# Two LSTMs on one core: one transpose of 256 columns per half instead of 192 and 64, and one set of products behind a wait

## The chip, the cores and the metric

The kernel runs on one core of a Trainium2 chip. The metric is the device time of one execution in microseconds; the median of the runs is given.

## The reference

x has 4 sequences of 1024 time steps with 512 features. Four stages each add their result to x: a sparsifying mask, an LSTM, a gated linear scan, and a second LSTM. Only the two LSTMs matter here:

```python
def step(carry, xw_t):                 # xw_t = x_t @ Wx + b, 4*512 columns
    prev_h, prev_c = carry
    a = xw_t + prev_h @ Wh
    i = jax.nn.sigmoid(a[:, :Hdim])
    f = jax.nn.sigmoid(a[:, Hdim:2 * Hdim])
    o = jax.nn.sigmoid(a[:, 2 * Hdim:3 * Hdim])
    g = jnp.tanh(a[:, 3 * Hdim:])
    next_c = f * prev_c + i * g
    next_h = o * jnp.tanh(next_c)
    return ((next_h, next_c), next_h)
x = x + _L1_cond_ref(x, cond_1024, L1_cond_Wx, L1_cond_Wh, L1_cond_b)
...
x = x + _L3_cond_ref(x, cond_1024, L3_cond_Wx, L3_cond_Wh, L3_cond_b)
```

With a batch of 4, Hdim = 512 and 1024 steps, each step needs the h of the step before.

## The kernel before

`program` runs five stages in turn: `load_and_sparsify`, `lstm` for the first LSTM (tiles named `p_...`), `gated_scan`, `lstm` for the second (tiles named `q_...`), `store`. The first LSTM also does part of the gated stage's work beside its steps (`Z` on TensorE, `gate` on ScalarE, `ratios` on VectorE, an SP queue of DMAs). All engines run their own instruction lists and meet by semaphores.

**Halves.** The 512 units are four chunks of 128. `first` holds chunks 0 and 1, `second` chunks 2 and 3. Each half has its own PSUM banks of gates: `PA0`, `PA1` and `PB0`, `PB1`, one used by the current four steps (v) and the other filled ahead with bias and x products. The gates of a half are 256 columns (8 blocks of 32): 192 for three of the gates (g, i, f; the 6 blocks called `gif`) and 64 for o.

**TensorE in a step** (`a_round` in the tensor block). `h_product` is one set: four products (one per 32 rows of the array) of one chunk k of h, high or low part of the weight, into one half. In order: wait for `h_a` (h of the first half from the step before); four sets of the first half with chunks 0 and 1; `in_between`, the first `BETWEEN` sets of the second half with chunks 0 and 1; wait for `h_b`; four sets of the first half with chunks 2 and 3, which set `gates_a`; `rest` (what `in_between` left) and four sets of the second half, which set `gates_b`; then four sets of x products (16 products) for later steps.

**VectorE in a step** (`a_round` in the vector block, the order written by hand): transposes of the first half's gates in 32 by 32 blocks from PSUM into `GT` (L749 gif, L750 o; both recorded at L692), the addition of h's high and low parts (`both_parts`, L697) into `PREA`, the second half's gif transpose (L754), `multiply` of the first half (i*g and f*c, L700), one addition for the first half's o and the second half's gif into `PREB` (L758, 32 elements), `new_c` of the first half (L703), the second half's o transpose (L761) and its addition into `PREA` (L763, 8 elements), then `whole_h` (L710) and `high_h` (L713) of the first half, `multiply` of the second, `low_h` (L718) of the first, which sets `h_a`, `new_c` of the second half, and `whole_h`, `high_h` and `low_h` of the second half, which sets `h_b`.

**ScalarE in a step**: tanh of the first half's three gates (L584, after `pre_a`), sigmoid of its o (L587, after `pre_b`), tanh of its c (L589, after `c_a`), tanh of the second half's gates (L590), sigmoid of its o (L593, after `preo_b`), tanh of its c (L595, after `c_b`). Sigmoids of i and f are taken as tanh of half the value.

**GpSimd** adds h to x and splits the next x in two parts, once in four steps.

Of the kernel before, what the change touches and what calls it, by code (L numbers as in the profile page):

```python
# [16 lines left out]
ALU = mybir.AluOpType  # L17
# [3 lines left out]
B, T, D = 4, 1024, 512  # L21
P = 128
NC = D // P
Q = 32
# [7 lines left out]
XCOLS = T * B  # L32
V = 4
VB = V * B
BETWEEN = 3
SUMS = NC * B
PREP = 6
XTAIL = 2 * UB
NF = NC // 2
# [10 lines left out]
GA = NG // 2  # L50
# [202 lines left out]
def lstm(nc, m, tag, x_all, weights, wh, b, wh_there, front=None):  # L253
# [9 lines left out]
    with ExitStack() as ctx:  # L263
        s = Sems(nc, ctx, tag, "bias biasd biasp exponent usual sxb xh xscaled xhi xw sq root prep zero br0 ones amaxk amax amaxall cond dbl hi lo "
                               "gates_a tr_a pre_a g_a pr_a c_a tc_a hi_a h_a "
                               "gates_b tr_b to_b pre_b preo_b g_b pr_b c_b tc_b hi_b h_b xadd "
                               + " ".join(f"wh{k}" for k in range(wh_there, NC))
                               + (" z chunk0 chunk1 chunk2 fic gsum rec ci ninfo stored tw cw next" if front else ""))
        sbt = lambda n, shape, dt=F32: ctx.enter_context(nc.sbuf_tensor(tag + n, shape, dt))
        pst = lambda n: ctx.enter_context(nc.psum_tensor(tag + n, [P, 512], F32))  # L270
        M = NF * B
# [20 lines left out]
        class Half:  # L292


            def __init__(self, name, chunk):
                at = 0 if chunk == 0 else GA
                self.ks = range(chunk, chunk + NF)
                self.chunks = slice(chunk, chunk + NF)
                self.cols = slice(chunk * B, (chunk + NF) * B)
                self.banks = [pst(f"P{name}{i}") for i in range(2)]  # L300
                self.at, self.gif, self.o = at, (at, at + 3 * NF), (at + 3 * NF, at + 4 * NF)
                pre, state = pst("PRE" + name), sbt("GB" + name, [P, 6 * M])

                self.pre_gif, self.pre_o = (pre[:, 0:3 * M], None) if chunk == 0 else (pre[:, M:4 * M], None)
                self.pre = pre

                blocks = state[:].rearrange("p (n m) -> p n m", m=M)
                self.tanhs = state[:].rearrange("p (n two m) -> p n two m", two=2, m=M)[:, :, 0, :]
                self.i_f, self.g_c, self.c = self.tanhs[:, 1:3, :], blocks[:, 0:2, :], blocks[:, 1, :]
                self.products = sbt("PR" + name, [P, 2, M])[:]  # L310
                self.tanh_c = tanhs_c[:, chunk * B:(chunk + NF) * B]
                self.sig_o = sbt("SIGO" + name, [P, M])
# [3 lines left out]
        if front:  # L316
            Z = pst("Z")
            FIC, GS, NORM = sbt("FIC", [P, 3, AB]), sbt("GS", [P, AB]), sbt("NORM", [P, 2, AB])
            turned = first.banks[1:] + second.banks[1:] + [first.pre, second.pre, tanhs_c, Z]
        assert first.o[1] == second.gif[0]  # L320
        first.pre_o, pre_o_and_gif, o_and_gif = second.pre[:, 0:M], second.pre[:, 0:4 * M], (first.o[0], second.gif[1])
        second.pre_o = first.pre[:, 3 * M:4 * M]
        wx_sb, stage, w16, wx16, junk = weights
        xt = x_all[:, 0:NC * XCOLS].rearrange("p (c n) -> p c n", c=NC)

# [216 lines left out]
        def _(act):  # L542
# [31 lines left out]
            def steps(scale, half_scale):  # L574
                nc.scalar.activation(one_sig[:], m.eps[:], ACT.Sigmoid)

                def gate(w, f, c):
                    return nc.scalar.activation(FIC[:, w], Z[:, w * AB:(w + 1) * AB], f, bias=m.bias2[:, w, bass.ds(c, 1)])

                def a_round(r, c=None, block=None):  # L580
                    for u in range(U):
                        now = act.snap(r * U + (u + 1))
                        act.wait_ge(s["pre_a"], now)
                        nc.scalar.activation(first.tanhs, first.pre_gif.rearrange("p (n m) -> p n m", n=3), ACT.Tanh,  # L584
                                             scale=half_scale).then_inc(s["g_a"], 1)
                        act.wait_ge(s["pre_b"], now)
                        nc.scalar.activation(first.sig_o[:], first.pre_o, ACT.Sigmoid, scale=scale)  # L587
                        act.wait_ge(s["c_a"], now)
                        nc.scalar.activation(first.tanh_c, first.c, ACT.Tanh, scale=0.5).then_inc(s["tc_a"], 1)  # L589
                        nc.scalar.activation(second.tanhs, second.pre_gif.rearrange("p (n m) -> p n m", n=3), ACT.Tanh,  # L590
                                             scale=half_scale).then_inc(s["g_b"], 1)
                        act.wait_ge(s["preo_b"], now)
                        nc.scalar.activation(second.sig_o[:], second.pre_o, ACT.Sigmoid, scale=scale)  # L593
                        act.wait_ge(s["c_b"], now)
                        nc.scalar.activation(second.tanh_c, second.c, ACT.Tanh, scale=0.5).then_inc(s["tc_b"], 1)  # L595
                        if c is not None and u == V - 1:
                            act.wait_ge(s["z"], act.snap(r - (AHEAD - 1)))
                            gate(0, ACT.Sigmoid, c)
                            gate(1, ACT.Sigmoid, c).then_inc(s["fic"], 1)
                        if c is not None and u == V:  # L600
                            gate(2, ACT.Identity, c).then_inc(s["fic"], 1)

                all_rounds(act, a_round)
# [9 lines left out]
        def _(dve):  # L613
# [73 lines left out]
            nc.vector.memset(H[:, 0, 0:NF], 0.0).then_inc(s["h_a"], 1)  # L687
            nc.vector.memset(H[:, 0, NF:], 0.0).then_inc(s["h_b"], 1)

            def transposed(half, v, cols):  # L690
                lo, hi = cols
                return nc.vector.transpose(GT[:, lo:hi, :].rearrange("p g n -> p (g n)"), half.banks[v][:, (lo - half.at) * Q:(hi - half.at) * Q])  # L692

            def both_parts(dst, u, cols):
                lo, hi = cols
                at = 2 * B * u
                return nc.vector.tensor_tensor(by_unit(dst), GT[:, lo:hi, at:at + B], GT[:, lo:hi, at + B:at + 2 * B], ALU.add)  # L697

            def multiply(half):
                return nc.vector.scalar_tensor_tensor(half.products, half.i_f, 1.0, half.g_c, ALU.add, ALU.mult)  # L700
# [39 lines left out]
            def a_round(r, c=None, block=None):  # L740
                for v in range(2):
                    for u in range(V):
                        now = dve.snap(r * U + (v * V + u + 1))
                        if u == 0:
                            dve.wait_ge(s["xadd"], dve.snap(r * 2 + (v + 1)))
                        if c is not None and v == 1:
                            ratios(r, u)
                        dve.wait_ge(s["gates_a"], now)
                        transposed(first, v, first.gif).then_inc(s["tr_a"], 1)  # L749
                        transposed(first, v, first.o)  # L750
                        dve.wait_ge(s["tr_a"], now)
                        both_parts(first.pre_gif, u, first.gif).then_inc(s["pre_a"], 1)
                        dve.wait_ge(s["gates_b"], now)
                        transposed(second, v, second.gif).then_inc(s["tr_b"], 1)  # L754
                        dve.wait_ge(s["g_a"], now)
                        multiply(first).then_inc(s["pr_a"], 1)
                        dve.wait_ge(s["tr_b"], now)
                        both_parts(pre_o_and_gif, u, o_and_gif).then_inc(s["pre_b"], 1)  # L758
                        dve.wait_ge(s["pr_a"], now)
                        new_c(first).then_inc(s["c_a"], 1)  # L760
                        transposed(second, v, second.o).then_inc(s["to_b"], 1)  # L761
                        dve.wait_ge(s["to_b"], now)
                        both_parts(second.pre_o, u, second.o).then_inc(s["preo_b"], 1)  # L763
                        dve.wait_ge(s["tc_a"], now)
                        whole_h(first, v, u)
                        high_h(first, u).then_inc(s["hi_a"], 1)
                        dve.wait_ge(s["g_b"], now)
                        multiply(second).then_inc(s["pr_b"], 1)
                        dve.wait_ge(s["hi_a"], now)
                        low_h(first, v, u).then_inc(s["h_a"], 1)  # L770
                        dve.wait_ge(s["pr_b"], now)
                        new_c(second).then_inc(s["c_b"], 1)
                        dve.wait_ge(s["tc_b"], now)
                        whole_h(second, v, u)
                        high_h(second, u).then_inc(s["hi_b"], 1)
                        dve.wait_ge(s["hi_b"], now)
                        low_h(second, v, u).then_inc(s["h_b"], 1)
                if c is not None:
                    ratios(r, V)
# [270 lines left out]
```

## Time and profile before

| | us |
|---|---|
| median of 3 runs | 7597.12 |
| lowest, highest | 7595.23, 7598.28 |
| the profiled execution | 7595.71 |
| its span | 7593.9 |

| engine | busy us | share of the span |
|---|---|---|
| TensorE, products (PE) | 5466.1 | 72% |
| TensorE, weight loads (PEld) | 4380.9 | 58% |
| VectorE (DVE) | 5604.1 | 74% |
| ScalarE (ACT) | 2249.0 | 30% |
| GpSimd (POOL) | 758.9 | 10% |

The spans of the two LSTMs are the two long even stretches; the first runs from about 200 to 3700 us and the second from about 4100 to 7500 us. The mean granted TensorE clock is 0.97 of full speed. Durations in a row reach from an instruction's start to the end of its writes, and instructions of one engine overlap: the next starts before the one before has ended. What counts in a queue is therefore the distance from start to start. Ends of TensorE's products are modelled.

### The profile page before, as it was taken

The numbers are of one execution on the slowest core, as the hardware profiler recorded it, in microseconds if no ns is written. First come the engines' busy times: TensorE is split into PE (matmuls) and PEld (weight loads), VectorE is DVE, ScalarE is ACT, GpSimd is POOL, SyncE is SP. The second block draws the span as 40 slices with busy tenths as digits, with TensorE's granted clock in tenths as the row PEclk, the third lists the DMA queues.
The fourth block names the chain that finished last, engine by engine and source line by source line (L and its number), as shares of the span: only waits on it lengthen the run. The fifth ranks groups of instructions, "written<-read, shape, count | busy, mean of one in ns | idle before, by whom it ended". The sixth has DMA issues, their size and how long they took to land. (4 is left out here: it accounts for less than half of the span.)

```text
span 7593.9 us, 410522 instructions
## 1 busy us (share of the span) xinstructions
PE 5466.1 (72%) x171584; PEld 4380.9 (58%) x171584; DVE 5604.1 (74%) x36104; ACT 2249.0 (30%) x12975; POOL 758.9 (10%) x2112
## 2 busy tenths in 40 slices
PE   1688888888888888888705777777777777767776
PEld 1566666666666666666604555555555555555555
DVE  8777777777777777777796666766666666666666
ACT  5322222322232222222343222222222222222222
POOL 4100000000000000000001000000000000000000
PEclk5999999999999999999959999999999999999999
DMA  3011111111111111111220000000000000000001
GB/s 105 11 33 34 34 34 33 33 30 34 34 34 33 34 30 34 34 34 34 81 74 1 0 0 0 0 0 0 0 0 0 0 0 0 0 0 0 0 0 44
DMA packets 263704, 167.32 MB, mean 22 GB/s; under 512 B 14192, under 2 KB 252912, under 8 KB 262640
## 3 DMA queue, kind: packets, MB, share of 16 engines
q1 hardware_dynamic: 263664, 166.82, 7.2%
q8 instruction: 21, 0.34, 0.0%
q14 instruction: 19, 0.16, 0.0%
HBM read 44.60 MB, written 24.64 MB: 9 GB/s over the span
## 5 line engine op out<-in xcount | busy, mean ns | idle before, releaser
L455 PE MATMUL q_PA<-scratch,q_H 128*8 128x256 f16 (+1 forms) x32768 | 1258.1, 274 | 1057.4 <-DVE q_H L718 1057.4
L455 PE MATMUL p_PA<-scratch,p_H 128*8 128x256 f16 (+1 forms) x32768 | 1258.5, 274 | 642.1 <-DVE p_H L718 635.6
L455 PEld LDWEIGHTS q_PA<-scratch,q_H 128*8 128x8 f16 (+1 forms) x32768 | 647.1, 90 | 1486.6 <-DVE q_H L718 1345.3
L455 PE MATMUL p_PB<-scratch,p_H 128*8 128x256 f16 (+1 forms) x32768 | 1249.9, 273 | 0.0
L455 PE MATMUL q_PB<-scratch,q_H 128*8 128x256 f16 (+1 forms) x32768 | 1249.4, 273 | 0.0
L455 PEld LDWEIGHTS p_PA<-scratch,p_H 128*8 128x8 f16 (+1 forms) x32768 | 646.4, 90 | 1027.4 <-DVE p_H L718 882.6
L692 DVE STREAM_TRANSPOSE q_GT<-q_PA 128x192 f32<-128x192 f32 (+1 forms) x2048 | 526.3, 295 | 744.8 <-PE q_PA L455 744.8
L692 DVE STREAM_TRANSPOSE p_GT<-p_PA 128x192 f32<-128x192 f32 (+1 forms) x2048 | 518.1, 291 | 494.7 <-PE p_PA L455 494.7
L455 PEld LDWEIGHTS p_PB<-scratch,p_H 128*8 128x8 f16 (+1 forms) x32768 | 833.3, 92 | 61.4
L455 PEld LDWEIGHTS q_PB<-scratch,q_H 128*8 128x8 f16 (+1 forms) x32768 | 833.4, 92 | 61.0
L584 ACT ACTIVATE q_GBA<-q_PREA 128x24 f32<-128x24 f32 x1024 | 194.7, 190 | 1896.7 <-DVE q_PREA L697 1896.7
L584 ACT ACTIVATE p_GBA<-p_PREA 128x24 f32<-128x24 f32 x1024 | 194.7, 190 | 1780.9 <-DVE p_PREA L697 1780.9
L692 DVE STREAM_TRANSPOSE p_GT<-p_PB 128x192 f32<-128x192 f32 (+1 forms) x2048 | 639.2, 312 | 0.5 <-PE p_PB L455 0.5
L692 DVE STREAM_TRANSPOSE q_GT<-q_PB 128x192 f32<-128x192 f32 (+1 forms) x2048 | 638.9, 312 | 0.0
L534 PE MATMUL p_Z<-xa,xb 128*128 x2976 | 463.8, 292 | 0.0
L534 PEld LDWEIGHTS p_Z<-xa,xb 128*128 128x128 f32 x2976 | 369.3, 190 | 104.8 <-issue 104.8
L433 POOL TENSOR_TENSOR xa<-xa,p_HH 128x64 f32 x256 | 94.2, 368 | 3147.2 <-DVE p_H L718 3147.2
L433 POOL TENSOR_TENSOR xb<-xb,q_HH 128x64 f32 x256 | 81.8, 320 | 3163.1 <-DVE q_H L718 3163.1
L697 DVE TENSOR_TENSOR p_PREA<-p_GT 128x24 f32<-128x24 f32 (+1 forms) x2048 | 369.2, 180 | 34.9
L697 DVE TENSOR_TENSOR q_PREA<-q_GT 128x24 f32<-128x24 f32 (+1 forms) x2048 | 366.8, 179 | 34.9
L718 DVE SCALAR_TENSOR_TENSOR q_H<-q_HH,q_H 128x8 f16<-128x8 f32 x2048 | 341.9, 167 | 35.4
L718 DVE SCALAR_TENSOR_TENSOR p_H<-p_HH,p_H 128x8 f16<-128x8 f32 x2048 | 341.5, 167 | 35.4
(243 smaller groups left out, 9320.3 us busy)
## 6 DMA issues: line engine op xcount, KB each, us to landing
xb<-scratch SPq DMA_DIRECT2D x372, 256.0 KB, 2.9
kept<-p_NORM SPq DMA_DIRECT2D x124, 128.0 KB, 1.9
scratch<-in_x_dram SPq DMA_DIRECT2D x8, 1024.0 KB, 5.6
out_dram<-xa SPq DMA_DIRECT2D x16, 512.0 KB, 6.1
scratch<-kept SPq DMA_DIRECT2D x4, 1984.0 KB, 7.9
xb<-kept SPq DMA_DIRECT2D x3, 1984.0 KB, 21.4
xb<-in_L_cond_Wx_dram SPq DMA_DIRECT2D x8, 384.0 KB, 5.8
xb<-in_L_cond_Wh_dram SPq DMA_DIRECT2D x8, 384.0 KB, 5.6
```

Source lines behind the costliest of these rows:

```text
L433: nc.gpsimd.tensor_tensor(here, here, HH[:, v].rearrange("p u (c b) -> p c u b", b=B), ALU.add).then_inc(s["xadd"], 1)
L455: last = nc.tensor.matmul(half.banks[buf][Q * j:Q * j + rows, 0:GA * Q], H[:, u, k, 0:rows], w16[:, part, k, j, half_cols(half)], start=False,
L534: last = nc.tensor.matmul(Z[:, w * AB:(w + 1) * AB], front.chunk(w)[:, k, :], xt[:, k, bass.ds(block * AB - AB, AB)], start=(k == 0), stop ...
L584: nc.scalar.activation(first.tanhs, first.pre_gif.rearrange("p (n m) -> p n m", n=3), ACT.Tanh, scale=half_scale).then_inc(s["g_a"], 1)
L692: return nc.vector.transpose(GT[:, lo:hi, :].rearrange("p g n -> p (g n)"), half.banks[v][:, (lo - half.at) * Q:(hi - half.at) * Q])
L697: return nc.vector.tensor_tensor(by_unit(dst), GT[:, lo:hi, at:at + B], GT[:, lo:hi, at + B:at + 2 * B], ALU.add)
L718: return nc.vector.scalar_tensor_tensor(nxt[:, :, B:2 * B], by_unit(HH[:, v, u, half.cols]), H_SCALE, nxt[:, :, 0:B], ALU.mult, ALU.subtract)
```

## The change

The transpose of a half takes all 256 columns in one instruction, and one addition of 32 elements follows it, into the half's own `PRE` bank. This replaces, for the first half, the transposes of 192 and 64 columns; for the second half, the transposes of 192 and 64; and the three additions (24, 32 and 8 elements) become two of 32. The semaphores `to_b` and `preo_b` go. On ScalarE the sigmoid of the first half's o follows its tanh with no further wait; the wait for `pre_b` moves behind the tanh of the first half's c. `BETWEEN` goes from 3 to 2, so one set of four products of the second half runs behind the wait for `h_b`, after the first half's sets, instead of ahead of it. Both LSTMs use the same code. The core of the diff:

```diff
-BETWEEN = 3
+BETWEEN = 2
...
-                self.at, self.gif, self.o = at, (at, at + 3 * NF), (at + 3 * NF, at + 4 * NF)
-                pre, state = pst("PRE" + name), sbt("GB" + name, [P, 6 * M])
-
-                self.pre_gif, self.pre_o = (pre[:, 0:3 * M], None) if chunk == 0 else (pre[:, M:4 * M], None)
-                self.pre = pre
+                self.at = at
+                self.pre, state = pst("PRE" + name), sbt("GB" + name, [P, 6 * M])
+                self.pre_gif, self.pre_o = self.pre[:, 0:3 * M], self.pre[:, 3 * M:4 * M]
...
-        first.pre_o, pre_o_and_gif, o_and_gif = second.pre[:, 0:M], second.pre[:, 0:4 * M], (first.o[0], second.gif[1])
-        second.pre_o = first.pre[:, 3 * M:4 * M]
...
                         nc.scalar.activation(first.tanhs, first.pre_gif.rearrange("p (n m) -> p n m", n=3), ACT.Tanh,
                                              scale=half_scale).then_inc(s["g_a"], 1)
-                        act.wait_ge(s["pre_b"], now)
                         nc.scalar.activation(first.sig_o[:], first.pre_o, ACT.Sigmoid, scale=scale)
                         act.wait_ge(s["c_a"], now)
                         nc.scalar.activation(first.tanh_c, first.c, ACT.Tanh, scale=0.5).then_inc(s["tc_a"], 1)
+                        act.wait_ge(s["pre_b"], now)
                         nc.scalar.activation(second.tanhs, second.pre_gif.rearrange("p (n m) -> p n m", n=3), ACT.Tanh,
                                              scale=half_scale).then_inc(s["g_b"], 1)
-                        act.wait_ge(s["preo_b"], now)
                         nc.scalar.activation(second.sig_o[:], second.pre_o, ACT.Sigmoid, scale=scale)
...
-            def transposed(half, v, cols):
-                lo, hi = cols
-                return nc.vector.transpose(GT[:, lo:hi, :].rearrange("p g n -> p (g n)"), half.banks[v][:, (lo - half.at) * Q:(hi - half.at) * Q])
-
-            def both_parts(dst, u, cols):
-                lo, hi = cols
+            def transposed(half, v):
+                return nc.vector.transpose(GT[:, half.at:half.at + GA, :].rearrange("p g n -> p (g n)"), half.banks[v][:, 0:GA * Q])
+
+            def both_parts(half, u):
                 at = 2 * B * u
-                return nc.vector.tensor_tensor(by_unit(dst), GT[:, lo:hi, at:at + B], GT[:, lo:hi, at + B:at + 2 * B], ALU.add)
+                return nc.vector.tensor_tensor(by_unit(half.pre[:, 0:4 * M]), GT[:, half.at:half.at + GA, at:at + B],
+                                               GT[:, half.at:half.at + GA, at + B:at + 2 * B], ALU.add)
...
                         dve.wait_ge(s["gates_a"], now)
-                        transposed(first, v, first.gif).then_inc(s["tr_a"], 1)
-                        transposed(first, v, first.o)
+                        transposed(first, v).then_inc(s["tr_a"], 1)
                         dve.wait_ge(s["tr_a"], now)
-                        both_parts(first.pre_gif, u, first.gif).then_inc(s["pre_a"], 1)
+                        both_parts(first, u).then_inc(s["pre_a"], 1)
                         dve.wait_ge(s["gates_b"], now)
-                        transposed(second, v, second.gif).then_inc(s["tr_b"], 1)
+                        transposed(second, v).then_inc(s["tr_b"], 1)
                         dve.wait_ge(s["g_a"], now)
                         multiply(first).then_inc(s["pr_a"], 1)
                         dve.wait_ge(s["tr_b"], now)
-                        both_parts(pre_o_and_gif, u, o_and_gif).then_inc(s["pre_b"], 1)
+                        both_parts(second, u).then_inc(s["pre_b"], 1)
                         dve.wait_ge(s["pr_a"], now)
                         new_c(first).then_inc(s["c_a"], 1)
-                        transposed(second, v, second.o).then_inc(s["to_b"], 1)
-                        dve.wait_ge(s["to_b"], now)
-                        both_parts(second.pre_o, u, second.o).then_inc(s["preo_b"], 1)
                         dve.wait_ge(s["tc_a"], now)
                         whole_h(first, v, u)
```

## Rows read from the trace of the kernel before

**Rows 1.** The page, groups: line, engine, operation, out<-in, count | busy, mean ns | idle.

```profile
L692 DVE STREAM_TRANSPOSE q_GT<-q_PA 128x192 f32<-128x192 f32 (+1 forms) x2048 | 526.3, 295 | 744.8 <-PE q_PA L455 744.8
```

**Rows 2.** Groups by shape, 5000 to 7000 us; the last, 1000 to 3000 us.

```profile
L692 DVE STREAM_TRANSPOSE q_GT<-q_PA 128x192 f32<-128x192 f32 x580 | 222.2, 383 | 419.4 <-PE q_PA L455 419.4
L692 DVE STREAM_TRANSPOSE q_GT<-q_PB 128x192 f32<-128x192 f32 x579 | 220.9, 382 | 0.0
L692 DVE STREAM_TRANSPOSE q_GT<-q_PB 128x64 f32<-128x64 f32 x579 | 140.4, 242 | 0.0
L692 DVE STREAM_TRANSPOSE q_GT<-q_PA 128x64 f32<-128x64 f32 x579 | 119.8, 207 | 0.0
L692 DVE STREAM_TRANSPOSE p_GT<-p_PB 128x64 f32<-128x64 f32 x577 | 139.8, 242 | 0.0
```

**Rows 3.** Stretches: length, busy time of PE, PEld, DVE, ACT, POOL, clock, DMA.

```profile
5000.00:6000.00 1000.00, 700.12 (x23720) 556.89 (x23708) 700.12 (x4927) 265.17 (x1739) 87.62 (x288) 1.00 0.00 0
```

**Rows 4.** VectorE and ScalarE, one step in order of time: start, us taken, instruction.

```profile
6000.55 0.17 DVE L718 SCALAR_TENSOR_TENSOR q_H<-q_HH,q_H 128x8 f16<-128x8 f32 x1
...
6001.44 0.52 DVE L692 STREAM_TRANSPOSE q_GT<-q_PA 128x192 f32<-128x192 f32 x2 [0.73 <-PE q_PA L455]
...
6001.88 0.17 DVE L697 TENSOR_TENSOR q_PREA<-q_GT 128x24 f32<-128x24 f32 x1
6001.99 0.38 DVE L692 STREAM_TRANSPOSE q_GT<-q_PB 128x192 f32<-128x192 f32 x1
6002.09 0.19 ACT L584 ACTIVATE q_GBA<-q_PREA 128x24 f32<-128x24 f32 x1 [1.84 <-DVE q_PREA L697]
6002.31 0.17 DVE L700 SCALAR_TENSOR_TENSOR q_PRA<-q_GBA 128x16 f32<-128x16 f32 x1
6002.41 0.20 DVE L697 TENSOR_TENSOR q_PREB<-q_GT 128x32 f32<-128x32 f32 x1
6002.52 0.16 DVE L703 SCALAR_TENSOR_TENSOR q_GBA<-q_PRA 128x8 f32<-128x8 f32 x1
6002.60 0.24 DVE L692 STREAM_TRANSPOSE q_GT<-q_PB 128x64 f32<-128x64 f32 x1
...
6002.72 0.18 ACT L589 ACTIVATE q_TC<-q_GBA 128x8 f32<-128x8 f32 x1
6002.83 0.17 ACT L590 ACTIVATE q_GBB<-q_PREB 128x24 f32<-128x24 f32 x1
6002.88 0.18 DVE L697 TENSOR_TENSOR q_PREA<-q_GT 128x8 f32<-128x8 f32 x1
6002.96 0.16 DVE L710 TENSOR_TENSOR q_HH<-q_SIGOA,q_TC 128x8 f32<-128x8 f32 x1
...
6003.11 0.17 DVE L700 SCALAR_TENSOR_TENSOR q_PRB<-q_GBB 128x16 f32<-128x16 f32 x1
6003.22 0.17 DVE L718 SCALAR_TENSOR_TENSOR q_H<-q_HH,q_H 128x8 f16<-128x8 f32 x1
6003.31 0.17 DVE L703 SCALAR_TENSOR_TENSOR q_GBB<-q_PRB 128x8 f32<-128x8 f32 x1
...
6003.51 0.18 ACT L595 ACTIVATE q_TC<-q_GBB 128x8 f32<-128x8 f32 x1 [0.24 <-DVE q_GBB L703]
6003.72 0.16 DVE L710 TENSOR_TENSOR q_HH<-q_SIGOB,q_TC 128x8 f32<-128x8 f32 x1 [0.25 <-ACT q_TC L595]
...
6003.99 0.17 DVE L718 SCALAR_TENSOR_TENSOR q_H<-q_HH,q_H 128x8 f16<-128x8 f32 x1
```

**Rows 5.** TensorE's products in the same step, in order of time.

```profile
6000.45 0.50 PE L455 MATMUL q_PB<-scratch,q_H 128*32 128x256 f16 x12
...
6000.78 0.61 PE L455 MATMUL q_PA<-scratch,q_H 128*32 128x256 f16 x16
...
6001.22 0.72 PE L455 MATMUL q_PB<-scratch,q_H 128*32 128x256 f16 x20
...
6003.45 0.61 PE L455 MATMUL q_PA<-scratch,q_H 128*8 128x256 f16 x16 [1.07 <-DVE q_H L718]
```

## The prediction: what the change does to the time

> **What bounds the kernel now.** I read the page's groups first: 2048 transposes of the first half's gates in the second LSTM, two a step, are its 1024 steps [rows 1], and the first LSTM runs as many in the same code. Then the groups of instructions in two quiet stretches: 579 steps in 2000 us of the second LSTM, 577 in 2000 us of the first, so 3.454 and 3.466 us a step [rows 2]; 2048 steps make about 7.09 of the 7.59 ms. The stretch table shows VectorE and TensorE each 70% busy in the second LSTM at full clock, so neither is simply full [rows 3]. The step's own order of time settles it [rows 4, 5]: every step is one loop of waits. In what follows a time is a start, counted from the start of the first half's transpose at 6001.44, set to 0, in hundredths as the trace gives them; I call the first and second half of the units A and B, and the 24 or 32 element addition "the add".
>
> The loop runs: A transposed (0; the row's two transposes last 0.52 together), add of A 0.44, B's large transpose 0.55, ScalarE's tanh of A's gates 0.65, A's products 0.87, add of B 0.97, new c of A 1.08, tanh of that c on ScalarE 1.28, h of A 1.52, B's products 1.67, A's low part 1.78, new c of B 1.87, tanh 2.07, h of B 2.28 [rows 4]. B's low part ends the loop: it ended at 6000.72, TensorE takes its next set of A at 6000.78, and the transposes of A begin 0.66 after that [rows 4, 5]. VectorE's idle time before A's transpose, 419.4 us in 580 waits (0.72 each), is this stretch of TensorE [rows 2]. The other idle stretch, 0.25 ahead of h of B, is ScalarE's tanh [rows 4].
>
> Between new c of A (1.08) and h of A (1.52) lies the point that matters. VectorE looks busy there: it does B's small transpose (1.16) and its add (1.44). But ScalarE needs this time too: its tanh of c starts 0.20 after new c starts, and the same tanh of B shows that h starts 0.21 after that [rows 4]. So 0.41 of the 0.44 is latency through ScalarE, and the two small instructions of B lie under it at nearly no cost.
>
> **The change part by part.**
>
> *A's transpose.* 192 columns and 64 columns become 256. B's two forms give 382 and 242 ns [rows 2], so 140 ns for 128 columns, or 70 ns for 64: 256 columns should take 452 ns. A's own pair gives 383 and 207 [rows 2], which is 88 ns for 64 and 471 in all. Bounds: no shorter than the 383 of 192 columns, no longer than the pair's 0.52 end to end [rows 4]. I take 452, because B's small transpose had to wait for nothing queued just ahead of it in the same bank. An instruction that needs a finished one starts 0.04 behind its end (B's small transpose ends at 1.16 + 0.24 = 1.40, its add starts at 1.44 [rows 4]). So the add of A starts at 0.49 instead of 0.44: +0.05 (bounds -0.02 to +0.12). Its 32 elements instead of 24 cost 0.20 against 0.17 [rows 4], +0.03 for ScalarE, which now waits for o's part too. In exchange A's sigmoid of o no longer waits for B's add; but tanh of c starts 0.20 after new c starts in A and in B alike, so the sigmoid ahead of it held nothing up, and nothing is gained.
>
> *One set of B behind the wait.* TensorE did 16 products of A and 12 of B between h of A and h of B. A set of 16 takes 0.44 (6000.78 to 6001.22), so four take 0.11; the 12 begin at 6000.45 and end their issue 0.33 later, at 6000.78, exactly where the next set of A starts, 0.06 after h of B was written [rows 4, 5]. After the change TensorE is ready 0.11 early and idles; A's products start no earlier than h of B allows, so A's gates gain at most the 0.01 between this 0.06 and the 0.05 that the start after h of A shows (6003.22 + 0.17 to 6003.45 is 0.06 too, so I take nothing). B's gates come four products later, +0.11, as everything behind the wait is queued in order. Is B's transpose waiting for them? Modelled ends say so: A's products end at 6001.39 and A's transpose starts 0.05 later; B's 20 end at 6001.94, and B's transpose starts 0.05 later, at 6001.99 [rows 4, 5]. No idle is recorded because VectorE's add, pipelined, is still in its last part. I take B's gates as binding: B's transpose starts at 0.66. If they are not, it starts behind the add, at 0.49 + 0.11 = 0.60; if they arrive by less, between these.
>
> *B's transpose and the chain to new c of A.* A's products follow B's transpose in VectorE's queue, 0.32 after it for 192 columns, so 0.39 for 256: 1.05 against 0.87. (ScalarE's tanh would allow 0.49 + 0.43 + 0.03 = 0.95.) The add of B needs the whole transpose: 0.66 + 0.45 + 0.04 = 1.15, and 0.10 behind the products is 1.15 as well; it was 0.97. New c of A follows 0.11 behind, and it needs the products' end, 1.05 + 0.18 + 0.04: 1.27 against 1.08, **+0.19**.
>
> *What was hidden under ScalarE.* B's small transpose and its add disappear. They took 0.36 of VectorE's queue (1.16 to 1.52), but 0.41 of the 0.44 remains as latency, so only 0.03 comes back: h of A starts at 1.27 + 0.41 = 1.68, **+0.16**. The freed VectorE time becomes idle time ahead of h of A.
>
> *Late part.* ScalarE's tanh of B's gates follows that of c 0.11 behind; its new place for the wait for B's add costs nothing, since that add is long done, and nothing else is queued behind it but B's sigmoid. B's products could start at 1.47 + 0.11 + 0.22 = 1.80 and do at 1.83. Everything from h of A to h of B then keeps its distances, so the gap of 0.77 between the two low parts stays, and with it TensorE's window of 28, now 24, products. The loop is longer by the same 0.16.
>
> *Sum.* +0.16 us in each of 2048 steps is 328 us. The first LSTM runs the same chain beside its other work: 12 ns more a step than the second shows how little that work adds [rows 2], and VectorE still has its wait for A's gates to put it into. On the profiled execution's 7595.71 us this gives 7923; the median of the runs shown, 7597.12, is within 1.5 us of it. No DMA, and none of GpSimd's work, is moved.
>
> On this the Trainium skill speaks the other way (Perfetto Trace Analysis, Optimizing Scalar/DVE Operations): larger operations help an engine that is saturated, as each instruction has an overhead of about 60 ns on SBUF and 125 ns on PSUM. An estimate from that page, two PSUM instructions and one SBUF instruction fewer, is 310 ns a step, or 635 us less. The stretch table's 70% and the two idle stretches say that VectorE isn't saturated [rows 3, 4]; the same section says that breaking up instructions can end a bubble elsewhere.
>
> **The rivals.**
>
> *B's gates don't bind.* If the moved set is hidden, B's transpose starts at 0.60, new c of A at 1.21, h of A at 1.62: +0.10 a step, 205 us, 7801. For it: the trace records no idle time ahead of B's transpose. Against it: the two ends that agree to 0.05.
>
> *The large transpose is dearer.* If 256 columns take the pair's 0.52, the add of A starts at 0.56, B's transpose at 0.67, its add at 1.23, new c of A at 1.34: +0.23, 471 us, 8067. For it: A's pair, which gives a steeper price than B's. Against it: one instruction saves a start.
>
> *Faster: VectorE's queue sets the step.* Then only starts in its queue count: B's small transpose and its add (0.36) and A's small transpose (0.13: 0.44 less the 0.52 - 0.21 at which it starts) go, and two times 0.07 for the columns and 0.02 for wider adds come back: -0.33 a step, -676 us, 6920. This needs h of A not to wait for tanh of c. What decides is new c of A: the step is shorter only if this comes less than 0.03 later than now, and that asks for the 64 added columns to cost nothing and B's gates to come unmoved. If both hold (add of A 0.42, B's transpose 0.55, products 0.87, new c 1.08) the 0.03 alone is left, -61 us, 7535, and this is the form in which I believe it most. Against it: ScalarE's 0.41, seen in every step in its other half as well, and the difference between 382 and 242 ns.
>
> *No change.* The same with less than half of the columns' price (0.03 for 64 instead of 0.07) and unmoved gates: the add of A at 0.44, B's transpose at 0.55, products 0.90, new c at 1.11, h of A at 1.52. 7596.
>
> **How the numbers follow.** Forecast (B's gates bind, 0.16 give or take 0.03, so 7860 to 7985): 0.60. B's gates don't bind, or only in part: 0.22. The dearer transpose: 0.10. Faster: 0.05. No change: 0.03. A measurement of this kernel tells 0.2%, some 15 us, from no change. Range: 7780 takes in the unbound gates with a little less for the columns; 8030 takes in the forecast's upper side (88 ns for 64 columns gives up to +0.18, 7964) and half of the way on to the dearer transpose. Faster 0.05, same 0.03, slower 0.92.
>
> **What would show it.** Right: one transpose of A of about 0.45; the add of A 0.49 behind its start; B's transpose 0.66 behind it; new c of A near 1.27; recorded idle time on VectorE ahead of h of A, released by ScalarE's tanh, about 0.25 as in B; steps of 3.61 us; TensorE with some 0.1 more idle time ahead of h of B's products. Wrong: no such idle time (VectorE's queue was the bound), B's transpose at 0.60 or less (gates hidden), or a transpose of 256 columns outside 0.40 to 0.50.

## The result and the profile after

The changed kernel takes 7852.41 us (7852.05 to 7854.38), beside 7597.7 us for the kernel before in the same comparison: 1.0335 times as long, 95% interval 1.0317 to 1.0353. That is 255 us more, 0.124 us for each of 2048 steps; 7923 was forecast, and the range was 7780 to 8030. The profiled execution took 7852.18 us with a span of 7850.3.

The groups by shape from 5000 to 7000 us answer to [rows 2]: group, count | busy us, mean ns | idle us before it and what ended it.

```profile
L685 DVE STREAM_TRANSPOSE q_GT<-q_PA 128x256 f32<-128x256 f32 x559 | 251.9, 451 | 403.4 <-PE q_PA L450 403.4
L685 DVE STREAM_TRANSPOSE q_GT<-q_PB 128x256 f32<-128x256 f32 x559 | 251.6, 450 | 0.0
L703 DVE TENSOR_TENSOR q_HH<-q_SIGOA,q_TC 128x8 f32<-128x8 f32 x558 | 91.0, 163 | 137.6 <-ACT q_TC L583 137.6
L703 DVE TENSOR_TENSOR q_HH<-q_SIGOB,q_TC 128x8 f32<-128x8 f32 x559 | 90.9, 163 | 137.3 <-ACT q_TC L589 137.3
```

Now 559 steps fit into 2000 us, 3.578 us each; it was 579, 3.454 us. The transpose of 256 columns takes 451 ns; 452 was worked out from the two old shapes. The third row shows what is new: VectorE had no recorded idle time ahead of h of the first half in the kernel before, and now it sits idle there for 137.6 us in 558 steps, 0.25 each, until ScalarE's tanh of c ends, just as it does in the second half (the fourth row).

The table of stretches answers to [rows 3] (length, busy time of PE, PEld, DVE, ACT, POOL, clock, DMA):

```profile
5000.00:6000.00 1000.00, 706.73 (x22916) 538.35 (x22912) 641.43 (x3909) 221.62 (x1674) 85.67 (x280) 1.00 0.00 0
```

VectorE's busy time fell from 700 to 641 us in 1000 us of the second LSTM, which is 2.30 us a step instead of 2.42: VectorE has less to do, and the step became longer all the same. The clock is full in both.

One step in order of time, after, answers to [rows 4, 5]: start, us taken, instruction. The PE and PEld rows at its end are TensorE's part of the step that follows.

```profile
6000.12 0.45 DVE L685 STREAM_TRANSPOSE q_GT<-q_PA 128x256 f32<-128x256 f32 x1 [0.73 <-PE q_PA L450]
6000.60 0.20 DVE L689 TENSOR_TENSOR q_PREA<-q_GT 128x32 f32<-128x32 f32 x1
6000.77 0.45 DVE L685 STREAM_TRANSPOSE q_GT<-q_PB 128x256 f32<-128x256 f32 x1
6001.15 0.13 DVE L693 SCALAR_TENSOR_TENSOR q_PRA<-q_GBA 128x16 f32<-128x16 f32 x1
6001.26 0.20 DVE L689 TENSOR_TENSOR q_PREB<-q_GT 128x32 f32<-128x32 f32 x1
6001.37 0.16 DVE L696 SCALAR_TENSOR_TENSOR q_GBA<-q_PRA 128x8 f32<-128x8 f32 x1
6001.56 0.18 ACT L583 ACTIVATE q_TC<-q_GBA 128x8 f32<-128x8 f32 x1 [0.47 <-DVE q_GBA L696]
6001.78 0.16 DVE L703 TENSOR_TENSOR q_HH<-q_SIGOA,q_TC 128x8 f32<-128x8 f32 x1 [0.25 <-ACT q_TC L583]
6002.05 0.17 DVE L711 SCALAR_TENSOR_TENSOR q_H<-q_HH,q_H 128x8 f16<-128x8 f32 x1
...
6002.54 0.16 DVE L703 TENSOR_TENSOR q_HH<-q_SIGOB,q_TC 128x8 f32<-128x8 f32 x1 [0.24 <-ACT q_TC L589]
6002.70 0.39 PE L450 MATMUL q_PB<-scratch,q_H 128*8 128x256 f16 x8
6003.03 0.32 PEld L450 LDWEIGHTS q_PA<-scratch,q_H 128*8 128x8 f16 x16 [0.23 <-DVE q_H L711]
6003.47 0.83 PE L450 MATMUL q_PB<-scratch,q_H 128*8 128x256 f16 x24
```

From the first half's transpose as 0, with A and B for the halves as in the prediction:

| start of | before | forecast | after |
|---|---|---|---|
| add of A | 0.44 | 0.49 | 0.48 |
| transpose of B | 0.55 | 0.66 | 0.65 |
| products of A | 0.87 | 1.05 | 1.03 |
| add of B | 0.97 | 1.15 | 1.14 |
| new c of A | 1.08 | 1.27 | 1.25 |
| tanh of c of A | 1.28 | 1.47 | 1.44 |
| h of A | 1.52 | 1.68 | 1.66 |
| low part of A | 1.78 | 1.94 | 1.93 |
| h of B | 2.28 | 2.44 | 2.42 |

The PE rows at the end show the moved set: 8 products of B ahead of the wait for B's h, 24 behind it. TensorE's weight loads (PEld) now record 0.23 of waiting for B's h ahead of A's second products; the kernel before recorded none there.

### The profile page after: what moved, and what is told of

The parts are those of the page before. It is cut to its first block and busy times, and to the rows that moved or that the text cites. A ratio compares the mean times of both kernels' runs of the same rounds, so it can differ in the third digit from the quotient of the medians.

```text
span 7850.3 us, 404378 instructions
## 1 busy us (share of the span) xinstructions
PE 5689.0 (72%) x171584; PEld 4385.6 (56%) x171584; DVE 5358.1 (68%) x29960; ACT 1998.8 (25%) x12975; POOL 760.4 (10%) x2112
## 5 line engine op out<-in xcount | busy, mean ns | idle before, releaser
L685 DVE STREAM_TRANSPOSE q_GT<-q_PA 128x256 f32<-128x256 f32 x1024 | 461.3, 451 | 743.5 <-PE q_PA L450 743.5
L685 DVE STREAM_TRANSPOSE p_GT<-p_PA 128x256 f32<-128x256 f32 x1024 | 453.4, 443 | 494.4 <-PE p_PA L450 494.4
L685 DVE STREAM_TRANSPOSE q_GT<-q_PB 128x256 f32<-128x256 f32 x1024 | 460.9, 450 | 0.0
L685 DVE STREAM_TRANSPOSE p_GT<-p_PB 128x256 f32<-128x256 f32 x1024 | 459.4, 449 | 0.0
L703 DVE TENSOR_TENSOR p_HH<-p_SIGOA,p_TC 128x8 f32<-128x8 f32 x1024 | 167.1, 163 | 252.4 <-ACT p_TC L583 252.4
L703 DVE TENSOR_TENSOR q_HH<-q_SIGOA,q_TC 128x8 f32<-128x8 f32 x1024 | 167.0, 163 | 252.5 <-ACT q_TC L583 252.5
```

Of the source, the lines that this page charges most:

```text
L685: return nc.vector.transpose(GT[:, half.at:half.at + GA, :].rearrange("p g n -> p (g n)"), half.banks[v][:, 0:GA * Q])
L703: return nc.vector.tensor_tensor(HH[:, v, u, half.cols], half.sig_o[:], half.tanh_c, ALU.mult)
```

## The experiments

**BETWEEN back at 3 in the changed kernel.**

```diff
-BETWEEN = 2
+BETWEEN = 3
```

> The changed kernel with BETWEEN back at 3; the merged transposes and additions stay. Theory (the moved set makes the second half's gates late): in the changed kernel the second half's transpose starts 0.655 us behind the first half's; the addition starts at 0.485 and would let it start about 0.11 later, at 0.595. With the set back ahead of the wait it starts there, and everything behind it comes 0.06 us earlier: 2048 x 0.06 = 123 us less than 7852, so 7725 to 7740. Rival (the set was hidden and VectorE's queue sets 0.655): 7852, no change.

Measured: 7724.58 us, 1.0171 [1.0154, 1.0188] of the kernel before, at the lower end of what was expected. In its order of time B's transpose starts 0.59 behind A's instead of 0.65:

```profile
6002.39 0.45 DVE L685 STREAM_TRANSPOSE q_GT<-q_PA 128x256 f32<-128x256 f32 x1 [0.72 <-PE q_PA L450]
...
6002.98 0.44 DVE L685 STREAM_TRANSPOSE q_GT<-q_PB 128x256 f32<-128x256 f32 x1
6003.57 0.16 DVE L696 SCALAR_TENSOR_TENSOR q_GBA<-q_PRA 128x8 f32<-128x8 f32 x1
6003.98 0.16 DVE L703 TENSOR_TENSOR q_HH<-q_SIGOA,q_TC 128x8 f32<-128x8 f32 x1 [0.25 <-ACT q_TC L583]
```

So the moved set wasn't hidden: it costs 128 us (7852.41 - 7724.58), half of the loss. The merged instructions alone cost the other half: 130 us, or 1.7%, over the 7594.72 of the kernel before beside this run.

**The moved set alone.** The kernel before with

```diff
-BETWEEN = 3
+BETWEEN = 2
```

> The kernel before with BETWEEN at 2 and nothing else changed. Theory: the second half's gates come four products, 0.11 us, later; its transpose moves from 0.55 to 0.65 behind the first half's, and the products, the additions, new c and h of the first half move by the same, as nothing in between has slack: 2048 x 0.107 = 219 us more, about 7815. Rival (hidden under the first half's transposes and addition): 7598. A rival that the set ahead of the wait kept the first half's gates back would make it faster than 7598.

Measured: 7774.2 us, 1.0236 [1.0219, 1.0253]; 179 us more than the 7594.72 beside it, less than the 219 expected. The groups by shape (5000 to 7000 us) now have recorded idle time of VectorE ahead of B's transpose, 22.1 us or 0.04 a step, of which [rows 2] had none. The row names no releaser; the edit moved nothing but the set:

```profile
L692 DVE STREAM_TRANSPOSE q_GT<-q_PA 128x192 f32<-128x192 f32 x565 | 216.6, 383 | 408.0 <-PE q_PA L455 408.0
L692 DVE STREAM_TRANSPOSE q_GT<-q_PB 128x192 f32<-128x192 f32 x564 | 215.9, 383 | 22.1
```

In the step at 6000.66 B's transpose starts 0.66 behind A's, 0.11 late as expected, and h of A 1.62 behind it, 0.10 late. The mean step, 3.54 us (565 in 2000) against 3.454, grew by less, 0.086; the rest of the difference is told at the end of this section, with GpSimd.

**The first half merged alone, with an added wait.** Of the changed lines:

```diff
-                        transposed(first, v, first.gif).then_inc(s["tr_a"], 1)
-                        transposed(first, v, first.o)
+                        transposed(first, v, whole_first).then_inc(s["tr_a"], 1)
...
-                        both_parts(pre_o_and_gif, u, o_and_gif).then_inc(s["pre_b"], 1)
+                        both_parts(second.pre_gif, u, second.gif).then_inc(s["pre_b"], 1)
...
+                        dve.wait_ge(s["so_a"], now)
                         dve.wait_ge(s["to_b"], now)
                         both_parts(second.pre_o, u, second.o).then_inc(s["preo_b"], 1)
```

The wait for `so_a`, ScalarE's sigmoid of the first half's o, keeps two engines out of one PSUM bank.

> The kernel before with only the first half's two transposes merged to 256 columns and one addition of 32 elements for it; the second half keeps its two transposes and has additions of 24 and 8 elements; BETWEEN stays 3. Theory: the first addition starts 0.047 us later (0.485 against 0.438), the second half's transpose at 0.593 against 0.546, and all behind it by 0.047: 2048 x 0.047 = 96 us more, 7680 to 7695; if GpSimd's work no longer meets the addition, some 14 us less. Rival (fewer instructions in VectorE's queue shorten the step by the 0.13 us that the small transpose took from start to start): about 7330.

Measured: 7876.56 us, 1.0371 [1.0354, 1.0389], far more than either the theory or its rival. Its order of time:

```profile
6001.61 0.45 DVE L692 STREAM_TRANSPOSE q_GT<-q_PA 128x256 f32<-128x256 f32 x1 [0.72 <-PE q_PA L455]
...
6002.76 0.17 DVE L703 SCALAR_TENSOR_TENSOR q_GBA<-q_PRA 128x8 f32<-128x8 f32 x1
6002.85 0.24 DVE L692 STREAM_TRANSPOSE q_GT<-q_PB 128x64 f32<-128x64 f32 x1
6003.19 0.18 DVE L697 TENSOR_TENSOR q_PREA<-q_GT 128x8 f32<-128x8 f32 x1
6003.28 0.15 DVE L710 TENSOR_TENSOR q_HH<-q_SIGOA,q_TC 128x8 f32<-128x8 f32 x1
```

The expectation missed two things. New c of A is 1.15 behind A's transpose, 0.07 late: with B's transpose left at 192 columns the chain through ScalarE's tanh is the later one, and the add of 32 elements puts its 0.03 on top of the 0.05 of the longer transpose. And B's small add starts 0.34 behind its transpose instead of 0.28, with h of A right behind it. What this instruction has more than in the kernel before is the second wait, though the sigmoid that it asks for had ended long before (started at 6002.41, took 0.17); the next run tests that.

**The same without the added wait.** The second half's o gets a tile of its own in SBUF, so `so_a` goes:

```diff
-        second.pre_o = first.pre[:, 4 * M:5 * M]
+        second.pre_o = sbt("PREOB", [P, M])[:]
...
-                        dve.wait_ge(s["so_a"], now)
                         dve.wait_ge(s["to_b"], now)
```

> As the run before with only the first half merged, but without its extra wait: the second half's o goes to a tile of its own in SBUF, so no wait for ScalarE's sigmoid stands ahead of its addition. In that run new c came 0.075 later than before (0.047 for the longer transpose and 0.03 for the wider addition on the way to ScalarE's tanh), and the small addition started 0.34 behind its transpose instead of 0.28. Theory (the added wait was the 0.06): 0.075 to 0.08 a step less 14 us for GpSimd's meeting: 7735 to 7750. Rival (the merged transpose itself costs all of it): 7876.

Measured: 7723.67 us, 1.0178 [1.0163, 1.0194], 135 us more than the 7588.81 beside it, a little below the range expected. The small add is back at 0.28 behind its transpose (6003.89 and 6004.17 in its order of time) and h of A starts 1.59 behind A's transpose:

```profile
6002.66 0.45 DVE L692 STREAM_TRANSPOSE q_GT<-q_PA 128x256 f32<-128x256 f32 x1 [0.73 <-PE q_PA L455]
...
6003.81 0.17 DVE L703 SCALAR_TENSOR_TENSOR q_GBA<-q_PRA 128x8 f32<-128x8 f32 x1
6003.89 0.24 DVE L692 STREAM_TRANSPOSE q_GT<-q_PB 128x64 f32<-128x64 f32 x1
6004.17 0.17 DVE L697 TENSOR_TENSOR q_PREOB<-q_GT 128x8 f32<-128x8 f32 x1
6004.25 0.15 DVE L710 TENSOR_TENSOR q_HH<-q_SIGOA,q_TC 128x8 f32<-128x8 f32 x1
```

So the added wait was the 0.06: in the kernel before the same addition, with one wait, goes to PSUM and starts 0.28 behind its transpose too [rows 4], so the other tile isn't the reason. And merging A's transposes costs as much by itself (135 us) as merging both (130 us: 7724.58 less 7594.72).

**The second half merged alone.** The first half keeps its two transposes; one addition of 40 elements takes its o and all of B:

```diff
-                        transposed(second, v, second.gif).then_inc(s["tr_b"], 1)
+                        transposed(second, v, whole_second).then_inc(s["tr_b"], 1)
...
-                        both_parts(pre_o_and_gif, u, o_and_gif).then_inc(s["pre_b"], 1)
+                        both_parts(pre_o_and_second, u, o_and_second).then_inc(s["pre_b"], 1)
...
-                        transposed(second, v, second.o).then_inc(s["to_b"], 1)
-                        dve.wait_ge(s["to_b"], now)
-                        both_parts(second.pre_o, u, second.o).then_inc(s["preo_b"], 1)
```

> The kernel before with only the second half's two transposes merged to 256 columns; one addition of 40 elements takes the first half's o and all of the second half; the first half keeps its transposes of 192 and 64 and its addition of 24; BETWEEN stays 3. Theory: the second half's transpose starts as before at 0.546, the addition behind it at 1.03 instead of 0.965, new c of the first half at about 1.15 instead of 1.075; from there 0.406 to h of the first half through ScalarE, 1.555 instead of 1.52, as the two small instructions that lay there cost only 0.04 of their 0.36: +0.035 to 0.04 a step, 70 to 82 us more, about 7670 to 7680. Rival (VectorE's queue sets the step): 0.36 less 0.07 for the columns and 0.02 for the wider addition, 0.27 a step, 553 us less, about 7045.

Measured: 7664.92 us, 1.0093 [1.0077, 1.011], 70 us more, the low end of what the theory has. VectorE's queue has two instructions a step fewer:

```profile
6002.67 0.52 DVE L691 STREAM_TRANSPOSE q_GT<-q_PA 128x192 f32<-128x192 f32 x2 [0.72 <-PE q_PA L455]
6003.22 0.45 DVE L691 STREAM_TRANSPOSE q_GT<-q_PB 128x256 f32<-128x256 f32 x1
6003.82 0.16 DVE L702 SCALAR_TENSOR_TENSOR q_GBA<-q_PRA 128x8 f32<-128x8 f32 x1
6004.22 0.16 DVE L709 TENSOR_TENSOR q_HH<-q_SIGOA,q_TC 128x8 f32<-128x8 f32 x1 [0.25 <-ACT q_TC L589]
```

New c of A starts at 1.15 instead of 1.08, h of A at 1.55 instead of 1.52, with VectorE idle for 0.25 between them. From new c to h of A it is 0.40 instead of 0.44: 0.04 is all that the removal of the small transpose and its addition gives back of their 0.36.

**The gap filled again.** The changed kernel, with the two removed kinds of instruction put back at their old place on data that nobody reads:

```diff
                         new_c(first).then_inc(s["c_a"], 1)
+                        nc.vector.transpose(SPARE[:].rearrange("p g n -> p (g n)"), second.banks[v][:, 3 * NF * Q:GA * Q]).then_inc(s["to_b"], 1)
+                        dve.wait_ge(s["to_b"], now)
+                        nc.vector.tensor_tensor(by_unit(SPARE2[:]), SPARE[:, :, 2 * B * u:2 * B * u + B],
+                                                SPARE[:, :, 2 * B * u + B:2 * B * u + 2 * B], ALU.add)
```

> The changed kernel with the two small VectorE instructions put back behind new c of the first half, on data that nobody reads: a transpose of 64 columns of the second half's gates into a spare tile and an addition of 8 elements from it into another. Theory (they lie under ScalarE's tanh): new c at 1.249, the transpose at 1.334, the addition 0.276 behind, h of the first half at 1.69 to 1.70 instead of 1.655: 0.04 a step, 80 us more than 7852, about 7930. Rival (VectorE's queue sets the step): 0.36 a step, 737 us more, about 8590.

Measured: 7895.41 us, 1.0405 [1.0389, 1.0421]. By the ratios (1.0405 less 1.0335 of some 7590) that is 53 us over the changed kernel, 0.026 a step (43 us by the two times, which have different runs of the kernel before beside them), for two instructions that take 0.36 of the queue:

```profile
6002.13 0.16 DVE L697 SCALAR_TENSOR_TENSOR q_GBA<-q_PRA 128x8 f32<-128x8 f32 x1
6002.20 0.24 DVE L754 STREAM_TRANSPOSE q_SPARE<-q_PB 128x64 f32<-128x64 f32 x1
...
6002.48 0.17 DVE L756 TENSOR_TENSOR q_SPARE<-q_SPARE 128x8 f32<-128x8 f32 x1
6002.56 0.15 DVE L704 TENSOR_TENSOR q_HH<-q_SIGOA,q_TC 128x8 f32<-128x8 f32 x1
```

From new c to h of A it is 0.43 here, against 0.41 in the changed kernel. That is less than the 0.04 expected: what the change took away was all but free.

**GpSimd's work moved, in the kernel before.** Starts of the same instruction in successive steps show one step of eight of some 3.55 us in the second LSTM of the kernel before, the others 3.43 to 3.46; in the second LSTM of the changed kernel there is no such step (3.57 to 3.59). The order of time of the kernel before, around such a step (first four rows) and around one where the same work of GpSimd is harmless (last three):

```profile
6018.63 0.52 DVE L692 STREAM_TRANSPOSE q_GT<-q_PA 128x192 f32<-128x192 f32 x2 [0.72 <-PE q_PA L455]
6018.96 0.32 POOL L397 TENSOR_TENSOR q_XH<-xb,q_SXB 128x64 f16<-128x64 f32 x1
6019.07 0.27 DVE L697 TENSOR_TENSOR q_PREA<-q_GT 128x24 f32<-128x24 f32 x1
6022.18 0.51 DVE L692 STREAM_TRANSPOSE q_GT<-q_PA 128x192 f32<-128x192 f32 x2 [0.72 <-PE q_PA L455]
...
6032.49 0.52 DVE L692 STREAM_TRANSPOSE q_GT<-q_PA 128x192 f32<-128x192 f32 x2 [0.72 <-PE q_PA L455]
6032.58 0.32 POOL L397 TENSOR_TENSOR q_XH<-xb,q_SXB 128x64 f16<-128x64 f32 x1
6032.93 0.17 DVE L697 TENSOR_TENSOR q_PREA<-q_GT 128x24 f32<-128x24 f32 x1
```

Where GpSimd's product starts 0.11 ahead of the add of A, the two overlap, that add takes 0.27 instead of 0.17 and the step 3.55 us (6018.63 to 6022.18); where it starts 0.35 ahead, it has ended (6032.90) when the add starts, and nothing happens.

Two other kernels have the same meeting without a longer step. The kernel before with `BETWEEN` at 2:

```profile
6018.69 0.32 POOL L397 TENSOR_TENSOR q_XH<-xb,q_SXB 128x64 f16<-128x64 f32 x1
6018.80 0.26 DVE L697 TENSOR_TENSOR q_PREA<-q_GT 128x24 f32<-128x24 f32 x1
6019.01 0.38 DVE L692 STREAM_TRANSPOSE q_GT<-q_PB 128x192 f32<-128x192 f32 x1
```

and the changed kernel:

```profile
6018.35 0.32 POOL L392 TENSOR_TENSOR q_XH<-xb,q_SXB 128x64 f16<-128x64 f32 x1
6018.51 0.22 DVE L689 TENSOR_TENSOR q_PREA<-q_GT 128x32 f32<-128x32 f32 x1
```

In all three the add ends 0.05 or 0.06 behind the end of the product. With the set moved alone the add is almost as long as in the kernel before (0.26), but B's transpose starts at its usual place, 0.65 behind A's (6018.36), and the step takes 3.55 (6018.36 to 6021.91) where an ordinary one takes 3.54: the delay lies under the wait for B's gates. In the changed kernel the add starts 0.16 behind the product instead of 0.11 and loses only 0.02, and that is hidden in the same way.

The experiment lets the last two of GpSimd's four instructions wait for the next step; the product takes the scaled x times a tile of ones, in place of x times the scale:

```diff
-                nc.gpsimd.tensor_tensor(hi, by_step(x), by_step(SXB[:]), ALU.mult).then_inc(s["xhi"], 1)
+                if step is not None:
+                    pool.wait_ge(s["h_b"], step)
                 pool.wait_ge(s["xscaled"], n)
+                nc.gpsimd.tensor_tensor(hi, by_step(XC[:]), by_step(XONE[:]), ALU.mult).then_inc(s["xhi"], 1)
                 pool.wait_ge(s["xhi"], n)
...
-                    parts_of_x(xt_ahead[:, :, bass.ds(r * UB + v * VB, VB)], v, pool.snap(r * 2 + (v + 3)))
+                    parts_of_x(xt_ahead[:, :, bass.ds(r * UB + v * VB, VB)], v, pool.snap(r * 2 + (v + 3)), pool.snap(r * U + (v * V + 2)))
```

> The kernel before; GpSimd's last two of four additions and products on x (the high and the low part) wait for the next step's h of the second half, and the high part is taken from the scaled x instead of x and scale, with the same result. Theory: in one step of eight GpSimd's product for the high part starts just ahead of the first half's addition, which then takes 261 ns instead of 172 and the step 3.55 us instead of 3.44; moved into the idle stretch behind h, it meets nothing: 128 rounds x 0.11 = 14 us less in the second LSTM and 0 to 24 us less in the first, so 7557 to 7581. Rival (the long step comes from the loop's end and not from GpSimd): 7595, no change.

Measured: 7553.52 us, 0.9954 [0.994, 0.9967], faster than both kernels and 35 us less than the 7588.81 beside it, within the 14 to 38 less that were expected.

```profile
5012.28 0.32 POOL L401 TENSOR_TENSOR q_XH<-q_XC,q_XONE 128x64 f16<-128x64 f32 x1 [2.75 <-DVE q_H L723]
5012.68 0.32 POOL L403 TENSOR_TENSOR q_XH<-q_XC,q_XH 128x64 f16<-128x64 f32 x1
5013.28 0.17 DVE L702 TENSOR_TENSOR q_PREA<-q_GT 128x24 f32<-128x24 f32 x1
```

GpSimd's last two instructions end ahead of the add of A, no addition into `PREA` takes more than 0.18 from 5000 to 7000 us, and the steps of the second LSTM take 3.42 to 3.45 us.

**The same move in the changed kernel**, beside the changed kernel itself.

> The changed kernel with the same move of GpSimd's high and low part behind the next step's h of the second half. Theory (the gain comes from the first half's addition no longer meeting GpSimd's product): in the changed kernel's second LSTM that addition starts 0.05 us later, the meeting costs it 24 ns instead of 90 and no step is long, so nothing is to be had there; in the first LSTM one step of eight has 280 ns instead of 200 in it and the step is 3.63 instead of 3.58 us, 128 rounds x 0.05 = 6 us, with up to as much again from the other steps beside GpSimd's work: 6 to 15 us less than the changed kernel run beside it. Rival (the move gains for another reason, in every kernel alike): 35 us less, as in the kernel before.

> The changed kernel itself, beside the run of it with GpSimd's work moved, so that the two are compared on one chip: 1.0335 times the kernel before, as measured.

Measured: 7844.68 us with the move, 1.0322 [1.0308, 1.0336]; 7852.33 us without, 1.0332 [1.0318, 1.0347]. The 8 us are in the expected 6 to 15 and far from the rival's 35. The intervals against the kernel before overlap, but the times themselves don't: the slowest run with the move took 7845.29 us and the fastest without it 7851.74. Most of what the move recovers in the kernel before wasn't there to recover in the changed one. The instructions of one tile in the first LSTM, 1000 to 3000 us, with shortest, median and longest duration in ns; first the changed kernel:

```profile
L689 DVE TENSOR_TENSOR p_PREA<-p_GT x557: 199/199/318, 1002.4 to 2999.3; 128x32 f32<-128x32 f32 x186
```

then with the move:

```profile
L694 DVE TENSOR_TENSOR p_PREA<-p_GT x559: 199/199/201, 1000.4 to 2999.9; 128x32 f32<-128x32 f32 x187
```

With the move no addition is prolonged any more in this stretch.

## Why the prediction was right where it was, and where it was not

The direction, the mechanism and the main terms held, and the time lay in the range. The forecast was 71 us too high: two terms were a little too large, and one statement failed.

- *The bound.* That the step is a chain of waits with 0.41 of latency through ScalarE, and that the two removed instructions lay under it, is shown twice: removed with the rest of B's merge they gave back 0.04 of their 0.36 a step, and put back on spare data they cost 53 us of the 737 that their place in the queue would make.
- *256 columns.* 452 ns forecast, 450 and 451 measured. The add of A came at 0.48, for 0.49 forecast and 0.44 before.
- *B's gates bind.* B's transpose was forecast at 0.66, from two modelled ends that were each followed by a transpose 0.05 later; it measured 0.65. With the set put back it starts at 0.59, where the rival with hidden gates had it (0.60), and 128 us come back. In the kernel before the set's price was 179 us, as the add of A came 0.04 earlier there and left less for the set to hide under.
- *Where the forecast was too high.* Two terms by 0.01 each: B's transpose came at 0.65 instead of 0.66, and the step from there to A's products, taken as 0.39 (0.32 and 0.07 for the columns), measured 0.38. New c, h and what follows came 0.02 earlier than forecast, so the ordinary step grew by 0.14 instead of 0.16, some 40 of the 71 us in 2048 steps.
- *The step that failed* is the sentence that none of GpSimd's work is moved. It wasn't moved in its own queue, but the meeting with the add of A that made one step of eight 0.11 longer in the second LSTM of the kernel before costs the changed kernel nothing there. Both parts of the change take from it: the longer transpose delays the add by 0.04, so that less of it meets the product, and the late gates of B hide what is left. 0.11 in one of eight steps is 0.014 a step on average, 14 us in the second LSTM, where the median step grew by 0.14 and the mean by 0.124. In the first LSTM the mean grew by the same (577 and 557 steps in 2000 us) and the median by 0.14 too, but its longer steps, which stand beside other work as well, weren't taken apart. The forecast used differences of a single ordinary step.
- *The rule on larger operations* (the Trainium skill, Perfetto Trace Analysis, Optimizing Scalar/DVE Operations) holds for a saturated engine; the estimate from that page's overheads was 635 us less. VectorE, 70% busy with two waits in each step, wasn't saturated, and the measured 255 us more agree with the same section's other sentence, that breaking up instructions may let work be completed sooner.
- *The faster rival* is refuted: none of the runs with fewer VectorE instructions was faster than the kernel before.

## What to carry to other kernels

In a recurrence, count an instruction by what waits for its end, not by its time on the engine: a small transpose and addition that lie behind the last instruction that another engine waits for can cost a tenth of their place in the queue (0.03 to 0.04 of 0.36 here), while 64 more columns in B's transpose, ahead of it, moved new c of A by all of their 0.07. Split so that the part that starts the next engine's work goes first, and fill the latency of that engine with the rest. When a start moves by 0.05 us, look for what other engines do at the old and at the new place; here one step in eight that was longer than the rest was the sign of such a meeting, and a wait elsewhere in the step could hide it.

## What the runs showed of the hardware that was not expected

- An addition on VectorE with both operands in SBUF took 0.27 instead of 0.17 us when a GpSimd product on SBUF (0.32 us) had started 0.11 us ahead of it, and its usual time when that had started 0.35 ahead and was over. In the three steps shown the addition ended 0.05 or 0.06 behind the product's end, as if it had to wait for it. Moving two GpSimd instructions away from it made the kernel before 0.46% faster. Which resource the two share isn't shown by these runs.
- A second wait ahead of one VectorE instruction took 0.06 us in each step, though the event that it waited for lay well back: 7876.56 us with it and 7723.67 without. The run without it also puts an eight-element result in SBUF instead of PSUM; 0.06 in 2048 steps is 123 of the 153 us, and what the rest is isn't shown.
- The prices of the parts don't add up: A's merge costs 135 us, B's 70, both 130. With A merged, its later add alone already sets new c of A through ScalarE; widening B's transpose too makes VectorE's queue the later of the two by 0.03 (new c at 1.18 against 1.15), and that 0.03 is what the freed gap behind new c gives back: h of A starts at 1.59 in both.
